# The next batch's norm spread over pairs, and router products moved into the next batch

## The edit

The statistics of the next batch are taken two tiles a pair in pairs 0 to 2, the means in pair 3, and the tiles are normalised in pairs 4, 5 and 6 (two, two, one). The router products of batches 0 to 2 run in pair 0 of the next batch, behind the second group of transposes (`turn_p` 0 and 1), and the transposes of x2 use other PSUM banks. In the last batch, the last two scores of pair 7 come before the value products of pair 6 instead of between and behind them.

```diff
-ENDED = [("x2T", g) for g in range(len(TURNS))] + [("L", 0)]
+ENDED = [("x2T", g) for g in range(len(TURNS))]
...
-                self.banks[u] = [[3, 0, 2][u[1]]]
+                self.banks[u] = [[4, 5, 7][u[1]]]
...
-def batch_units(last):
+def batch_units(b):
...
+        units += [("Q", p), ("K", p)]
+        if p == 1 and b:
+            units += [("L", b - 1)]
+        units += [("S", p, i) for i in DOWNWARD]
...
-    return units + ([] if last else VALUES[EARLY:]) + ENDED
+    return units + ([] if last else VALUES[EARLY:]) + ENDED + ([("L", b)] if last else [])
...
GpSimd, body
-                            if p == NPAIR - 3 and not last:
+                            if p == 3 and not last:
                                 rstd_of(norm_no(b, 0))
...
TensorE
+                    def route(fr, b):
+                        u = ("L", b)
+                        claim(fr, u)
+                        pe.wait_ge(wr_in, 16)
+                        for i in range(NT):
+                            for c in range(CC):
+                                mm = nc.tensor.matmul(work[0:SIZE[i], fr.banks[u][0], E * i:E * i + E],
+                                                      x2T[:, c, START[i]:START[i] + SIZE[i]], wr[:, c, :],
+                                                      start=(c == 0), stop=(c == CC - 1))
+                        mm.then_inc(unit_ready, 1)
...
+                            if b and p == 0:
+                                pe.wait_ge(unit_free, frames[b].is_free(("x2T", len(TURNS) - 1)))
                             turn_p(b, p, 0)
...
                             turn_p(b, p, 1)
+                            if b and p == 0:
+                                route(fr, b - 1)
                             weigh(b, p, 0)
...
                                 scores(fr, nxt, 3)
                                 scores(fr, nxt, 2)
+                            if last and p == NPAIR - 2:
+                                scores(fr, nxt, 1)
+                                scores(fr, nxt, 0)
                             weigh(b, p, 1)
                             weigh(b, p, 2)
                             weigh(b, p, 3)
-                            if more:
+                            if more and not (last and p == NPAIR - 2):
                                 scores(fr, nxt, 1)
                             weigh(b, p, 4)
                             weigh_first(b, p)
-                            if more:
+                            if more and not (last and p == NPAIR - 2):
                                 scores(fr, nxt, 0)
...
                         turn_x(fr, "x2T", norm_no(b, 1, last))
-                        u = ("L", 0)
...
+                        if last:
+                            pe.wait_ge(unit_free, fr.is_free(("x2T", len(TURNS) - 1)))
+                            route(fr, b)
...
VectorE, body
                             take_turned(b, p, 1)
-                            if p < NT and not last:
-                                stats_of(b + 1, p)
-                            if p == NPAIR - 3 and not last:
+                            if b and p == 0:
+                                take_logits(fr, b - 1)
+                            if p < 3 and not last:
+                                for i in range(2 * p, min(2 * p + 2, NT)):
+                                    stats_of(b + 1, i)
+                            if p == 3 and not last:
                                 mean_of(norm_no(b, 0), 0, NT)
-                            if p == NPAIR - 2 and not last:
-                                dve.wait_ge(xhat_free, b + 1)
-                                xhat_of(b + 1, norm_no(b, 0), 0, NT)
+                            if p in (4, 5, 6) and not last:
+                                if p == 4:
+                                    dve.wait_ge(xhat_free, b + 1)
+                                    dve.wait_ge(rstd_done, norm_no(b, 0) + 1)
+                                xhat_tiles(b + 1, 2 * p - 8, min(2 * p - 6, NT))
```

More of the change, by code:

```diff
@@ L132, in is_hi @@
         return self.hi0 + self.hi[u]
-def batch_units(last):
-    units = []
+def batch_units(b):
+    units, last = [], b == B - 1
     for p in range(1, NPAIR):
-        units += [("Q", p), ("K", p)] + [("S", p, i) for i in DOWNWARD]
+        units += [("Q", p), ("K", p)]
+        if p == 1 and b:
+            units += [("L", b - 1)]
+        units += [("S", p, i) for i in DOWNWARD]
     if not last:
@@ L261, in fusion_block_kernel @@
             start = Frame(FIRST, 0, 1, 0, values_apart=True)
[L262 to L270, removed]
+            frames = [start]
+            for b in range(B):
+                f = frames[-1]
+                frames.append(Frame(batch_units(b), f.ready0 + f.n_ready, f.free0 + f.n_free, f.hi0 + f.n_hi, f.left))
             def batches(begin, body):
@@ L275, in batches @@
                 for b in range(B):
-                    body(b, frame_of(b, b == B - 1), b == B - 1)
+                    body(b, frames[b + 1], b == B - 1)
             def norm_no(b, which, last=False):
@@ L504, in turn_x @@
                                     at = c * 256 + (i - tiles[0]) * 128
-                                    mm = nc.tensor.transpose(work[:, fr.banks[u][0], at:at + SIZE[i]],
+                                    mm = nc.tensor.transpose(banks[fr.banks[u][0]][:, at:at + SIZE[i]],
                                                              xhat[0:SIZE[i], i, c * 128:(c + 1) * 128],
@@ L884, in xhat_of, with xhat_tiles @@
                         dve.wait_ge(rstd_done, n + 1 + (1 if lo else 0))
+                        xhat_tiles(b, lo, hi)
+                    def xhat_tiles(b, lo, hi):
                         for i in range(lo, hi):
@@ L914, in take_values, with take_logits @@
                                                   banks[fr.banks[u][0]][0:KSIZE[i], :]).then_inc(unit_free, 1)
+                    def take_logits(fr, b):
+                        u = ("L", b)
+                        if b == 0:
+                            dve.wait_ge(logit_zero, 1)
+                        dve.wait_ge(unit_ready, fr.is_ready(u))
+                        src = work[:, fr.banks[u][0], 0:NT * E].rearrange("p (i e) -> p i e", e=E)
+                        nc.vector.tensor_copy(logit[0:T0, b * NT:b * NT + 1, :], src[0:T0, 0:1, :])
+                        nc.vector.tensor_copy(logit[:, b * NT + 1:(b + 1) * NT, :], src[:, 1:NT, :]).then_inc(unit_free, 1)
                     def masked(fr, p, i):
@@ L1092, in body @@
                             dve.wait_ge(unit_ready, fr.is_ready(u))
-                            src = work[:, fr.banks[u][0], :].rearrange("p (c n) -> p c n", c=CC)[:, :, 0:hi - lo]
+                            src = banks[fr.banks[u][0]][:, :].rearrange("p (c n) -> p c n", c=CC)[:, :, 0:hi - lo]
                             nc.vector.tensor_copy(x2T[:, :, lo:hi], src).then_inc(unit_free, 1)
[L1095 to L1100, removed]
+                        if last:
+                            take_logits(fr, b)
                     batches(begin, body)
```

## The computation

```python
h = concat([patch_tokens(x), txt], axis=1)               # (4, 549, 256)

xn = layernorm(h)
q, k, v = (einsum('ntc,hdc->nhtd', xn, w) for w in (w_q, w_k, w_v))
a = softmax(where(causal, -inf, einsum('nhtd,nhsd->nhts', q, k) / 8))
h = h + einsum('nhts,nhsd->nthd', a, v).reshape(4, 549, 1024) @ w_o

x2 = layernorm(h)
probs = softmax(x2 @ w_router)                            # (4, 549, 8)
weights, idx = top_k(probs, 2)
weights = softmax(weights)
y = silu(x2 @ gate[e]) * (x2 @ up[e]) @ down[e]           # for each expert e
h = h + sum over the two chosen experts of weights * y
```

## Baseline

| | before |
|---|---|
| median of three runs | 912.04 us (907.68 to 914.57) |
| the profiled execution, time | 913.05 us |
| the profiled execution, span | 911.3 us |
| granted TensorE clock, mean of the span | 0.939 |
| TensorE matmul (PE) | 813.6 us, 89% |
| VectorE (DVE) | 528.8 us, 58% |
| ScalarE (ACT) | 409.4 us, 45% |
| GpSimd (POOL) | 375.6 us, 41% |

### Its profile

One profiled execution on the slowest core, in us unless ns is written; L12 is line 12 of the kernel. 1 busy time (PEld: TensorE's weight loads), 2 busy tenths in 40 slices (PEclk: granted clock), 3 DMA queues, 4 the chain that ended last, 5 costly groups with the idle time before them and its releaser, 6 DMA issues. The chain is left out here.

```text
span 911.3 us, 18207 instructions
## 1 busy us (share of the span) xinstructions
PE 813.6 (89%) x6272; PEld 659.7 (72%) x6272; DVE 528.8 (58%) x1564; ACT 409.4 (45%) x1156; POOL 375.6 (41%) x460
## 2 busy tenths in 40 slices
PE   4899998999999999999999999883479999999991
PEld 4767776877776787777687777673468887888881
DVE  2677767656678665767764766645804443444441
ACT  2257777506776714777641766620013232322230
POOL 1036556304665603566420434501524444455542
PEclk9799999999999999999998999986559999999997
DMA  9503333112343203333301000004853666633324
GB/s 224 172 20 121 128 107 115 59 62 94 116 140 119 80 24 108 119 109 122 107 11 50 2 1 2 1 2 156 296 185 70 158 179 185 185 59 59 59 41 117
DMA packets 57328, 90.34 MB, mean 99 GB/s; under 512 B 5975, under 2 KB 27081, under 8 KB 57193
## 3 DMA queue, kind: packets, MB, share of 16 engines
q1 hardware_dynamic: 49176, 78.16, 25.8%
q0 software_dynamic: 8064, 11.02, 7.2%
HBM read 53.11 MB, written 37.68 MB: 100 GB/s over the span
## 5 line engine op out<-in xcount | busy, mean ns | idle before, releaser
L417 POOL TENSOR_TENSOR prob<-prob,share 128x549 f32<-128x549 f32 (+4 forms) x288 | 187.1, 684 | 178.1 <-DVE share L938 178.1
L737 ACT ACTIVATE prob<-prob,low 128x549 f32<-128x549 f32 (+4 forms) x320 | 168.8, 530 | 94.6 <-DVE low L932 94.6
L932 DVE CUSTOM_DVE_ANT_0 prob<-work,mask 128x552 f32<-128x552 f32 (+4 forms) x320 | 134.5, 458 | 45.9 <-PE work L553 45.2
L1250 POOL DMA_INDIRECT ysum<-yb,row x42 | 66.5, 1583 | 110.0 <-DMA ysum<-yb,row 74.1
L613 PE MATMUL y_text<-shared,v_mem 128*64 128x512 f32 (+4 forms) x640 | 100.7, 426 | 0.9 <-DVE shared L963 0.9
L425 POOL TENSOR_TENSOR shared<-shared,es_hi 128x512 fp32r<-128x512 f32 x48 | 52.1, 1106 | 87.5 <-ACT es_hi L768 87.5
L490 PE MATMUL work<-xhi,weights_a 128*128 128x276 f32 x256 | 79.4, 310 | 8.7 <-DVE low L932 7.3
L718 ACT ACTIVATE qk_hi<-work 128x552 fp32r<-128x552 f32 x64 | 40.4, 631 | 101.5 <-PE work L492 101.5
L492 PE MATMUL work<-xhi,weights_b 128*128 128x276 f32 x256 | 76.2, 298 | 0.0
L491 PE MATMUL work<-xlo,weights_a 128*128 128x276 f32 x256 | 76.0, 297 | 0.0
L584 PE MATMUL turned<-ident,prob 128*128 128x128 f32 x448 | 69.8, 285 | 5.6 <-POOL prob L417 5.6
(11 more groups left out here) (198 smaller groups left out, 1979.5 us busy)
## 6 DMA issues: line engine op xcount, KB each, us to landing
ring<-wsplit SPq DMA_DIRECT2D x16, 1536.0 KB, 9.7
wsplit<-es_hi SPq DMA_DIRECT2D x48, 256.0 KB, 2.7
wsplit<-shared SPq DMA_DIRECT2D x48, 256.0 KB, 3.1
shared<-_L_ffn_kernel_gating_EDF SPq DMA_DIRECT2D x16, 256.0 KB, 2.7
shared<-in_L_ffn_kernel_up_EDF SPq DMA_DIRECT2D x16, 256.0 KB, 2.7
shared<-in_L_ffn_kernel_down_EFD SPq DMA_DIRECT2D x16, 256.0 KB, 2.8
out<-ysum SPq DMA_DIRECT2D x1, 2196.0 KB, 8.6
acc<-in_txt SPq DMA_DIRECT2D x4, 512.0 KB, 9.0
```

The lines of the kernel that those rows point to most:

```text
L417: nc.gpsimd.tensor_tensor(rows, rows, share[0:SIZE[i], p % 2, i, h:h + 1].to_broadcast([SIZE[i], SEEN[i]]), ALU.mult).then_inc(norm_done, 1)
L737: nc.scalar.activation(rows, rows, ACT.Exp, scale=-1.0, bias=low[0:SIZE[i], p % 2, i, h:h + 1], accum_out=total[0:SIZE[i], p % 2, i, h:h + ...
L932: nc.vector.tensor_tensor_reduce(dst, src, m, 1.0, 3.0e38, ALU.add, ALU.min, low[rows, p % 2, i, h:h + 1]).then_inc(unit_free, 1)
```

## Expected

The prediction took TensorE to bound the attention stage; 6.8 us from waits, 3.5 us from the clock after batch ends and 0.7 us from the last pair made 11.0 us, giving 901 us, range 893 to 910 us.

## Measured

The kernel now needs 0.77% less time.

| | before | after |
|---|---|---|
| median of 15 runs each | 911.46 us (907.64 to 914.94) | 904.48 us (901.92 to 907.47) |
| ratio, with its 95% interval | | 0.9923 (0.9906 to 0.9940) |
| span of the profiled execution | 911.3 us | 903.1 us |
| end of the last batch's router products | 626.75 us | 618.67 us |
| VectorE busy | 528.8 us | 534.8 us |

The kernel became 0.77% faster, 7.0 us by the medians. In the traces 8.1 us of the gain lie ahead of the second stage.

The account below looks back on a forecast made before the run.

Parts of the forecast that it names:

- these waits in three batches: Batch ends: TensorE's waits for the x2T copies before the router products (about 2.7 us) and for the logits (1.3 us) go.
- the clock at the batch ends: After each batch end: low clock loses 5.6 us; closing the broken stretch ahead brings back 3.5 us.
- the 6.8 us forecast: Attention stage: TensorE's waits for x2T copies (2.7 us), logits (1.3 us) and masks (2.8 us) go, together 6.8 us.
- the last pair: Last pair: first transposes start no sooner; scores split the gap; the 4 us at clock 0.50 behind may recover; 0.7 us counted.
- The waits for the masks: Pair where VectorE normalises all five tiles: scores' three mask waits, 2.8 us, go; two tiles a pair should fit idle time.
- The way to a slower time: Pair 0: router products and logit copy delay masks and scores by 3 us a batch, dips only move; about 915 us.

## Afterwards

### Why the prediction was right in direction and range, and too high in its sum

The forecast was 901 us, from 11.0 us of gain; 904.5 us was measured, 7.0 us of gain and inside the range of 893 to 910 us.

**The main cause of the gain is the batch end.** TensorE no longer waits there for the copies of x2T and for the logits. The three batch ends, each with pair 0 of the next batch, shrank by 1.84, 1.64 and 3.25 us, 6.7 of the 8.1 us by which the attention stage ended earlier. At the first, from the end of the values to the scores in the next batch's first pair, the stretch that holds the same 88 matmuls in both took 13.71 us before, of which TensorE was busy 12.41 us, and 11.90 us after, all of them busy: the 1.30 us of waiting are gone, and 0.5 us of busy time with them. With the router products moved alone the kernel took 905.55 us (ratio 0.9916, 0.9885 to 0.9947), the same as the whole change within its interval. The forecast had 4.0 us for these waits in three batches; where both traces have one equal dip the batch ends gave 1.84 and 1.64 us, some 5.2 us in three. This step was right and a little small.

**The step that failed is the clock at the batch ends, counted with 3.5 us.** A dip is a stretch at half clock. The forecast took the dips behind the batch ends as the result of the broken stretch of transposes, waits and small products ahead of them, and expected most to come back if it closes. The waits went, and the dips did not: the first moved from 202.8 to 205.7 us. At the three batch ends TensorE stood at half clock for 10.2 us instead of 13.7 us, worth 1.7 us, all of it at the third; with the router products moved alone it was 17.1 us. Taking the router products of batches 0 to 2 out as well, with their 2.2 us each, shortened the three batch ends by another 10.75 us, 6.6 us for the products and about 4 us for dips that then did not come. So the small products were part of the cause, and they were only moved.

**The largest miss has no term in the forecast: three new dips in pair 7 of batches 0 to 2.** They cost 1.2, 1.3 and 1.4 us against the same stretch in a trace without a dip there. With them the traces add up: the waits gave an estimated 7.3 us (5.0 us at the batch ends, 2.3 us from the norm) against the 6.8 us forecast, the clock at the batch ends 1.7 against 3.5 us, the last pair 2.2 against 0.7 us, a dip in pair 6 of batch 2 that did not come again 0.4 us, and the new dips took 4.0 us. That is 7.6 us, and 0.4 us lies in the kernel's opening, of the 8.1 us by which the attention stage ended earlier. That the sum lay in the range owes something to errors that partly cancel.

**The waits for the masks, counted with 2.8 us, went, and in this trace dips took what they brought.** Pair 6 did become 1.2 us shorter in each of the first two batches. But 0.3 us of it was lost before, in pairs 4 and 5, where the tiles are normalised beside GpSimd's subtractions at 1.02 to 1.32 us instead of 0.40 us: the forecast took VectorE's idle time as if a tile cost the same there. And pair 7 gave back 1.33, 1.46 and 2.48 us, most of it in a dip. With the norm put back the way it was, and the rest of the change kept, the last router products ended at 618.75 instead of 618.67 us in the trace; the times (904.83 us, a ratio of 0.9950 to the kernel before, against 0.9923 for the whole change, with intervals that overlap) leave open whether the spreading is worth nothing or some 2.5 us. With the norm spread alone (908.91 us) the trace had no dip there and a batch netted 0.8 us, so the mechanism is real and small. That the dip is what ate the gain is shown by filling the gap before pair 7 with ten idle transposes: pair 7 then gave back 0.14 and 0.12 us in the first two batches, and the time fell to 897.97 us.

**The last pair, counted with 0.7 us, gave 2.2 us in the trace, where the shorter half clock is enough to account for it.** The forecast was right that GpSimd sets the first transposes: they start at 584.2 us, which is 590.0 us before less the 5.9 us won ahead of them. The half clock shrank from 6.8 and 3.4 us to one dip of 3.4 us. With the scores moved alone (907.28 us) this stretch shrank by 0.65 us, as much as in two kernels without them; where they were added to the moved router products it shrank by 2.36 instead of 0.71 us. So the 2.2 us are not shown to come from the scores by themselves.

**The way to a slower time did not come**: with the router products inside pair 0, the scores waited for masks only in the last pair of the last batch, and pairs 1 to 3 of every batch took their old time within 0.03 us.

What stays open is why a dip falls on one thin stretch and not on another of the same kind. The norm spread alone had the 1.4 us gap before pair 7 and no dip, and the kernel before had one of 1.27 us and no dip; with the gap filled two dips were missing in places that the filling did not touch. Each trace is one execution. Nor is the move of the router products parted from the other PSUM banks that came with it. The Trainium skill, "TensorE: Matmul & The Clock Gate", Part 1, says that the clock has two states, and that a monitor sets it by how busy the engine was. The traces agree on the two states, with 1.0 and 0.5 (2.4 and 1.2 GHz); the dip at 205.7 us came where the profile shows TensorE busy without a break, which that sentence does not explain. The Trainium skill, in the same part of that page, also calls the number of slow matmuls at a kernel's start "run-variable". The traces agree: with the last pair's scores moved alone the same opening ended 2.75 us earlier than in the kernel before, with 3.4 instead of 10.2 us at half clock.

### What to carry to other kernels

A wait on the engine that sets the time is worth its own length where the work behind it can close up, and the batch ends here paid that. But before counting the clock that a dip seems to cost, look at what stands ahead of the dip: if thin work stays, the dip can move instead of going, and a gain won next to a remaining gap can be spent on a new one. Where a gap cannot be closed, idle matmuls in it may pay: with ten of them, 1.26 us, in each of three batches this kernel took 6.5 us less, part of which came from dips elsewhere. Medians taken on different chips or occasions are compared through the kernel before beside each, not directly. When work moves to another engine's idle time, look at who works beside it there.

### What the runs showed of the hardware that was not expected

- With ten transposes that nobody reads in a gap of 1.39 us, in each of three batches, the trace had 10.2 instead of 23.9 us at half clock, and the time was 897.97 instead of 904.48 us.
- The granted clock fell to 0.50 behind stretches in which TensorE was busy all the time, at 205.7 us in the kernel after, where 20 products of 8 columns stand just ahead; without these products it stayed at 1.00 at all three batch starts, and with them it fell at nine of twelve in four traces.
- Eight transposes behind a gap of 1.39 us took 1.94 us in the kernel after, where a dip fell on them, and 1.20 us behind a gap of 1.38 us with the norm spread alone, where none did.
- VectorE's normalisation of one tile took 0.40 us alone and 1.02 to 1.32 us beside GpSimd's subtraction of 512 columns.
